# Row maxima of causal attention computed up to two quads ahead, and turned inside the score loop

**Profile.** The page is one execution under the profiler, slowest core; times in us unless marked ns, Lnnn a source line. Parts: engine busy times, 40 slices in busy tenths (PEclk is TensorE's granted clock), DMA queues, the critical chain, the costliest instruction groups (busy, mean ns, idle before and its releaser), DMA issues. The chain is left out here.

```text
span 4635.7 us, 152069 instructions
## 1 busy us (share of the span) xinstructions
PE 3975.0 (86%) x65488; PEld 2532.7 (55%) x65488; DVE 3143.6 (68%) x5691; ACT 2529.2 (55%) x4127; POOL 2050.2 (44%) x1002
## 2 busy tenths in 40 slices
PE   3488888568999899999899999999998999899997
PEld 2133333246666666666666656666665666666664
DVE  7366666556777677777677767677776777677763
ACT  2143443335665656566666566555665565656553
POOL 1100000045555555555555555555555555555552
PEclk7698998779999999999999999999999999999998
DMA  2321220023121222222221212222122222121212
GB/s 78 48 38 28 36 37 14 19 65 84 48 56 46 53 83 52 52 52 54 80 52 48 55 45 56 77 54 57 48 53 80 55 52 52 48 52 48 55 48 67
DMA packets 168742, 246.15 MB, mean 53 GB/s; under 512 B 44694, under 2 KB 70932, under 8 KB 166292
## 3 DMA queue, kind: packets, MB, share of 16 engines
q1 hardware_dynamic: 168084, 236.48, 21.0%
HBM read 49.31 MB, written 10.49 MB: 13 GB/s over the span
## 5 line engine op out<-in xcount | busy, mean ns | idle before, releaser
L1545 POOL TENSOR_TENSOR qkr<-byc,rn 128x1024 f32<-128x1024 f32 x384 | 722.0, 1901 | 1080.1 <-DVE rn L640 1074.7
L1538 POOL TENSOR_TENSOR byc<-byc,bys 128x1024 f32<-128x1024 f32 x384 | 909.9, 2370 | 372.7 <-DVE byc L1352 370.0
L559 DVE TENSOR_REDUCE mx<-p_max 128x1 f32<-128x512 f32 (+3 forms) x768 | 397.1, 553 | 282.9 <-PE p_max L412 153.2
L1006 PEld LDWEIGHTS ptr<-pT,v_win 64*64 64x64 f32 x18432 | 403.9, 138 | 212.4 <-issue 207.6
L546 ACT ACTIVATE p_t<-p_exp 128x1024 f32<-128x1024 f32 (+1 forms) x320 | 289.4, 937 | 419.2 <-PE p_exp L441 303.1
L1006 PE MATMUL ptr<-pT,v_win 64*64 64x32 f32 x18432 | 437.1, 223 | 89.8 <-issue 89.4
L1162 ACT ACTIVATE qT<-ptr 128x512 f32<-128x512 f32 x384 | 208.7, 595 | 495.6 <-PE ptr L952 483.9
L952 PEld LDWEIGHTS ptr<-ident,qkr 128*128 128x128 f32 x3072 | 362.2, 142 | 213.1 <-issue 186.1
L1360 DVE TENSOR_REDUCE ss<-sq 128x16 f32<-128x1024 f32 x384 | 460.0, 1215 | 0.0
L1017 PE MATMUL psc<-oT,wo_s 128*128 128x128 f32 x3072 | 396.6, 284 | 63.8 <-ACT oT L1207 63.8
L1017 PEld LDWEIGHTS psc<-oT,wo_s 128*128 128x128 f32 x3072 | 382.9, 199 | 125.1 <-issue 123.2
(11 more groups left out here) (150 smaller groups left out, 7402.4 us busy)
## 6 DMA issues: line engine op xcount, KB each, us to landing
v_win<-v_s SPq DMA_DIRECT2D x768, 128.0 KB, 2.4
v_win<-v_s SPq DMA_DIRECT2D x768, 64.0 KB, 2.0
xs<-h_t SPq DMA_DIRECT2D x96, 128.0 KB, 2.3
q_stack<-qk_parts SPq DMA_DIRECT2D x144, 64.0 KB
k_stack<-qk_parts SPq DMA_DIRECT2D x144, 64.0 KB
wqkv_in<-in_L_ffn_Wqkv SPq DMA_DIRECT2D x6, 1536.0 KB
qk_parts<-parts SPq DMA_DIRECT2D x16, 384.0 KB, 2.9
rot_next<-c_rotary SPq DMA_DIRECT2D x6, 1024.0 KB
```

Of the source, the lines that this page charges most:

```text
L559: dve.tensor_reduce(mx[:, c0 // 512, h, I:I + 1], p_max[:, n % 2, 0:c1 - c0], X, ALU.max)\
L1006: mm = pe.matmul(ptr[64 * s:64 * s + 64, a, pp * P + W * r:pp * P + W * r + W], v, pT[at:at + 64, s, pp, W * r:W * r + W], start=True, sto ...
L1538: pool.tensor_tensor(byc[:, j % 2, part, :], byc[:, j % 2, part, :], bys[:, part, :], ALU.add).then_inc(added, 1)
L1545: pool.tensor_tensor(qkr[:, part, :].rearrange("p (h d) -> p h d", d=HD), byc[:, j % 2, part, :].rearrange("p (h d) -> p h d", d=HD), rn[: ...
```

**Timings so far.**

| what | value |
|---|---|
| three runs | 4614.85, 4621.94, 6304.89 us; median 4621.94 |
| the profiled execution, its own time | 4637.47 us |
| its span | 4635.7 us |
| TensorE (PE) busy | 3975.0 us, 86% |
| VectorE (DVE) busy | 3143.6 us, 68% |
| ScalarE (ACT) busy | 2529.2 us, 55% |
| causal attention | about 200 to 890 us of the span |
| 300 to 350 us: PE, DVE, ACT busy | 43.48, 29.46, 26.15 us of 50 |
| granted TensorE clock, 300 to 350 us | 0.93 of full speed |
| VectorE waiting for the pieces of `p_max`, 240 to 890 us | 122.9 + 81.0 us |
| TensorE's first score matmul waiting for the maxima's transfer, 240 to 890 us | 11.8 us, 13 times |
| instruction queue | 523 packets, 8.57 MB |

**Task.**

```python
q, k, v = (proj(q_w), proj(k_w), proj(v_w))
scores = jnp.einsum('bhid,bhjd->bhij', q, k) / math.sqrt(HEAD_DIM)
scores = scores + alibi[None]
scores = jnp.where(causal[None, None], scores, -jnp.inf)
attn = jax.nn.softmax(scores, axis=-1)
out = jnp.einsum('bhij,bhjd->bhid', attn, v)
out = out.transpose(0, 2, 1, 3).reshape(b, l, D_MODEL)
return out @ o_w
...
x = x + _L0_attn_ref(_layernorm(x, axis=-1), ...)
```

**Change tried.** Of the 48 pieces of a quad, 16 are issued two quads ahead, at the end of that quad's score units and around its output transposes (`pieces(two, 1, ...)`). The other 32 are spread over the first 15 score units of the quad directly before. The maxima are merged and turned behind unit 16 (counted from 0) of that quad, and behind units 17, 18 and 19 come three pieces each of the quad after. VectorE's order follows. The loop over b becomes straight-line code on TensorE and VectorE; ScalarE and SyncE keep theirs. Nothing else of the program changes.

```diff
--- before.py
+++ after.py
@@ -288,8 +288,9 @@
     PACKS = [[(0, 0)], [(1, 0), (7, 7 * P)], [(2, 0), (6, 6 * P)], [(3, 0), (5, 5 * P)], [(4, 0)]]
     NP = len(PACKS)
     NPI = 4 * len(PIECES)
-    HEAD = 6
-    TURN_AT = [NPI - 6] * (QUADS - 1) + [NPI - 18]
+    LEAD = 16
+    LAST = 15
+    TURN = 16
     ctx = ExitStack()
     with ctx:
         def sb(name, shape, dt=F32):
@@ -486,45 +487,51 @@
                     mm = pe.matmul(p_pv[:, i * P:(i + 1) * P], onT[:, i * P:(i + 1) * P], wo[:, :], start=True, stop=True)
                 mm.then_inc(proj_a, 1)
 
-            def quad(b, q, ahead):
-
-                after = (b, q + 1) if q + 1 < QUADS else (b + 1, 0)
-                done = [0]
-
-                def pieces(upto):
-                    while ahead and done[0] < upto:
-                        max_piece(*after, done[0])
-                        done[0] += 1
-
-                first, last = HEAD, TURN_AT[q]
-                pieces(first)
+            def following(b, q, by):
+
+                G = b * QUADS + q + by
+                return (G // QUADS, G % QUADS) if G < B * QUADS else None
+
+            def quad(b, q):
+
+                one, two = following(b, q, 1), following(b, q, 2)
+                done = [LEAD, 0]
+
+                def pieces(of, i, upto):
+                    while of is not None and done[i] < upto:
+                        max_piece(*of, done[i])
+                        done[i] += 1
+
                 for k in range(NP):
                     for h in range(4):
+                        at = 4 * k + h
                         scores_t(b, q, k, h)
-                        pieces(first + (last - first) * (4 * k + h + 1) // (4 * NP))
+                        pieces(one, 0, min(NPI, LEAD + (NPI - LEAD) * (at + 1) // LAST))
+                        if at == TURN and one is not None:
+                            turn_max(*one)
+                        if at > TURN:
+                            pieces(two, 1, 3 * (at - TURN))
                     if k >= 1:
                         pv(b, q, k - 1)
                 pv(b, q, NP - 1)
-                pieces(last + 3)
+                pieces(two, 1, 11)
                 turn_o(b, q)
                 if q == QUADS - 1:
-                    pieces(last + 6)
+                    pieces(two, 1, 13)
                     turn_all(b)
-                    pieces(last + 9)
+                    pieces(two, 1, 15)
                     out_proj(b)
-                pieces(NPI)
-                if ahead:
-                    turn_max(*after)
+                pieces(two, 1, LEAD)
 
             pe.wait_ge(wo_in, START + 16)
             for n in range(NPI):
                 max_piece(0, 0, n)
             turn_max(0, 0)
-            with pe.Fori(0, B - 1) as b:
+            for n in range(LEAD):
+                max_piece(0, 1, n)
+            for b in range(B):
                 for q in range(QUADS):
-                    quad(b, q, True)
-            for q in range(QUADS):
-                quad(B - 1, q, q + 1 < QUADS)
+                    quad(b, q)
 
         @block.scalar
         def _(act):
@@ -597,33 +604,34 @@
                 dve.sem_inc(dve_gate, 1)
                 dve.tensor_copy(vc[:, :, :, :], va[:, bass.ds(b * NB, NB), :, :]).then_inc(v_cur, 1)
 
-            def quad(b, q, ahead):
-                after = (b, q + 1) if q + 1 < QUADS else (b + 1, 0)
-                at = TURN_AT[q] + 3
-                if ahead:
-                    maxima(*after, 0, at)
+            def following(b, q, by):
+                G = b * QUADS + q + by
+                return (G // QUADS, G % QUADS) if G < B * QUADS else None
+
+            def quad(b, q):
+                one, two = following(b, q, 1), following(b, q, 2)
+                if one is not None:
+                    maxima(*one, LEAD, NPI)
+                    merge(*one)
+                if two is not None:
+                    maxima(*two, 0, 11)
                 normalise(b, q)
+                if two is not None:
+                    maxima(*two, 11, LEAD)
                 if q == QUADS - 1:
-                    if ahead:
-                        maxima(*after, at, at + 8)
                     dve.wait_ge(proj_a, START + b + 1)
                     xb = x_all[:, bass.ds(b * NB, NB), :]
                     dve.tensor_tensor(xb, xb, p_pv[:, :].rearrange("p (i n) -> p i n", n=P), ALU.add).then_inc(x1_ok, 1)
-                    if ahead:
+                    if b + 1 < B:
                         take_v(b + 1)
-                        at += 8
-                if ahead:
-                    maxima(*after, at, NPI)
-                    merge(*after)
 
             take_v(0)
             maxima(0, 0, 0, NPI)
             merge(0, 0)
-            with dve.Fori(0, B - 1) as b:
+            maxima(0, 1, 0, LEAD)
+            for b in range(B):
                 for q in range(QUADS):
-                    quad(b, q, True)
-            for q in range(QUADS):
-                quad(B - 1, q, q + 1 < QUADS)
+                    quad(b, q)
 
 
 BASE = 16
```

**Outcome.** Change in run time: -0.96%.

| | kernel before | changed kernel |
|---|---|---|
| median | 4622.57 us | 4574.85 us |
| ratio to before, 95% interval | | 0.9904 (0.9879 to 0.9928) |
| the profiled execution: span | 4635.7 us | 4571.9 us |
| last residual sum of the attention stage begins at | 884.26 us | 837.14 us |
| ordinary quad, clock at full speed | none | 38.63 us |

The account below looks back on a forecast made before the run. It took in-order PE (TensorE) as the attention stage's limit; 41 us from twelve ordinary ends plus 24 from three batch's ends, less about 4 at the start, gave 61 off 4622: 4561 us, between 4530 and 4592.

Parts of the forecast that it names:

- The end without merge and transfer, 2.8 us behind the transposes, 5.0 us less: Quad's end: only normalisation and five maxima remain between output transposes and next scores, about 2.8 us in place of 7.8.
- A piece among the scores costs 0.32 us, five cost 1.6 us: Score units: each added piece costs 0.32 us, from quads of 36 and 24 pieces (31.1 and 27.2 us); five cost 1.6.
- The clock and the stalls cancel, about 1 us each: Ordinary quad: clock regained at the shorter gap offsets stalls of three pieces a unit, about 1 us each.
- the 3.4 forecast: Ordinary quad's end: 5.0 us less, minus 1.6 us for five pieces, gains 3.4 us; twelve give 41 us.
- A batch's end gains 8 us, three times: Batch's end: 14.9 us less, minus 5.4 for 17 pieces and about 1.5 of new waiting; three give 24 us.
- The loop's jump, 3.6 us at each of three ends: Batch's end: 3.6 us of the 23.2 us gap is issue time at the jump, and goes with the loop.
- The start pays 4 us for ten more pieces: Start of the attention stage: ten more pieces cost about 4 us.
- the forecast way to the other side: Code fetch stalls 3.6 us sixteen times (58 us), VectorE's pace adds 2 us a quad: about 4650 us; no separate chance.

Follow-up runs that it names:

- filled old order: Kernel before, loop over b written out and useless fp32 matmuls added where TensorE waits at a quad's end: 4580.98 us against 4623.37, ratio 0.9901.
- filled changed kernel: Changed kernel with the same useless matmuls added at a quad's end and a batch's end: 4557.99 us against 4623.37 for the kernel before, ratio 0.9849.

**Why the prediction was right, and where its steps were not.**

The forecast was 4561 us, 61 us less, in a range of 4530 to 4592; measured was 4574.85 us, 48 us less. The main cause of the measured outcome is that the quad's end is shorter. From the last value product to the next scores it takes 5.2 us in place of 10.2, and at a batch's end 7.8 in place of 20.9 to 23.3, because the merge, the turn and the transfer of the maxima now run under score units. The pieces (a score matmul for the row maxima and VectorE's reduction of it, 48 a quad) that moved among the scores take 2.5 us a quad of it back. In the attention stage, 47.1 us shorter, the twelve ordinary ends give 30 us less some 13 for stretches of low clock, the three batch's ends 21 us, the last two quads 11 us more, and the start costs 4. The loop written out alone gave 12 us (4611.0 us against 4623.4), 8 of them in this stage. The clock is not the main cause: in the old order it cost about 1 us a quad, and the changed kernel still loses 13 us to it.

- **The end without merge and transfer, 2.8 us behind the transposes, 5.0 us less.** Right: 2.9 us, 4.9 less.
- **A piece among the scores costs 0.32 us, five cost 1.6 us.** Here the step failed, by size. It was taken from quads with 24 and 36 pieces. At full clock the score units and value products take 29.55 us in the old order (28 + 8 pieces) and 33.6 us in the new one (32 + 9 and the turn), 4.0 us more, so 0.8 us for each of the five, the turn counted in. With all 48 in the first 15 units, seven pieces more in the score units than the changed kernel has, the stretches took 39.65 us, 6.1 us more, 0.87 us each. TensorE's waits for VectorE's reductions grow with the pieces, from 1.1 us of the stretch with 36 to 3.1 us with 41 and 5.2 us with 48. Where three pieces follow one unit, the third finds both halves of `p_max` full, and TensorE, which works in order, stands before its scores (0.79, 0.29 and 0.62 us of waiting behind three such units).
- **The clock and the stalls cancel, about 1 us each.** Only partly. With the old order and TensorE kept busy at the quad's end most quads took 40.0 us at clock 1.00, where the same order without that took 40.9 and the kernel before 41.1, so the clock is worth about 1 us there, as forecast. The stalls are in the 4.0 us above and are larger. An ordinary end without low clock gains 2.5 us in place of the 3.4 forecast, 11 us less over twelve. And six quads kept a stretch of low clock, 13 us in all, which the forecast did not have.
- **A batch's end gains 8 us, three times.** Right twice: the intervals of a batch without low clock are three of 38.63 us and one of 42.95, 158.8 us in place of 173.9; less three ordinary gains of 2.5 us that leaves 7.6 us. The third end had been 20.9 us and not 23.2, as it held no jump, and gains 6 us. The new wait of 1.6 us behind the residual sum was forecast as 1.5.
- **The loop's jump, 3.6 us at each of three ends.** Wrong in number. The trace has it twice, 3.60 and 3.68 us of issue time, and the third end, where the loop is left, has none. With the loop alone written out the two ends became 1.9 us shorter each and the third 0.4 us longer. The kernel still gained 12 us, as three jumps would have given, and that agreement is luck: 8.3 us of it lie in the attention stage, 3.8 us of these at the two ends, and what made other quads shorter is open. The Trainium skill, "Runtime: NRT & Kernel Launch", section on instruction fetch mechanics, says that a taken branch out of the fetched window has to bring in its target first; the issue time at both jumps, gone without the loop, agrees with it, though no view here shows the fetch itself.
- **The start pays 4 us for ten more pieces.** Right in size only: the first quad's copy of the outputs begins at 240.06 us in place of 236.08. The first scores are only 0.5 us later (205.52 against 205.04), so the ten pieces ahead of them cost next to nothing, and the rest is paid in the first quad's score units, which hold five pieces more and the turn.
- **Not in the forecast: the run-out.** The last two quads have no second quad to work for. The intervals between their output copies fall from 41.49 and 35.47 to 34.64 and 26.63 us, 10.7 us more than two ordinary gains.

Together 61 - 11 - 13 - 3 + 11 is 45 us, near the 47.1 us of the stage, so the forecast came near partly by luck: its misses were balanced in part by one gain that it had not seen. Of the forecast way to the other side, one half, fresh code stalling as the jump did, is excluded by the 4611.0 us of the loop alone. The other half, VectorE pacing the pieces three to a unit at 2 us a quad more, came about: the score units grew by 4.0 us in place of 1.6.

What makes the look-ahead necessary is shown too. With the early turn kept and the sixteen pieces of the second quad taken back into the first 15 score units, the kernel took 4625.8 us, no faster than before, though its quad's end was 2.0 us and its clock full in all ordinary quads. A piece there costs 0.63 us, 0.37 us of TensorE's busy time and 0.24 us of waiting for reductions; under the last units and at the end, where TensorE waits in any case for a copy, a normalisation or the turn, it costs 0.44. The waiting is not only the length of the reduction. With reductions of 0.354 us in place of 0.553 both orders gained about 4 us a quad, and the distance between them stayed (2.9 against 3.0 us). The hand-overs between the engines for each piece were not taken apart. The reverse, the look-ahead without the early turn, was not run, so how much it would give by itself is not shown.

**What to carry to other kernels.**

Work moved from a wait into a stretch that looks busy has to be priced by the rate that it will have there: a marginal price between 24 and 36 pieces did not hold at 41. What happens at a loop's end is counted in the trace and not in the source: three batches in the loop made two jumps. A chain that ends a stage is best started where the in-order engine has other work, and what fills the place behind it should be work of the stage after next, since the next stage's own must all be done before the chain. And an experiment is read by the stage it touches: one of these hit the expected kernel time while 21 of the 24 us between the two spans lay in layers that it did not change.

**What the runs showed of the hardware.**

TensorE's clock fell to 1.2 GHz at the end of each of the old quads. At the end of quad 1 it fell at 283.5 us and rose at 290.3; from the end of the transposes (279.58) to the fall TensorE was busy 1.5 of 3.9 us. Useless matmuls in the waits kept it at 2.4 GHz over whole ordinary quads. With the end cut to 5.2 us the fall came in only some of the quads and at other places, once inside the last value product (4.46 us in place of 2.77). With an end of 2.0 us and all pieces among the scores it came in no ordinary quad. The Trainium skill, "TensorE: Matmul & The Clock Gate", Part 1, ties the half rate to the engine's activity; the filled runs agree with it, all but one ordinary quad.

The six layers behind the attention stage took 21 us less in the filled old order than in the same order without the filling (3711 against 3732 us of the profiled spans), and 13 us less in the filled changed kernel (3722 against 3735). Their code is the same. Why is open; nothing here isolates it.
